# C's rows copied one chunk later, and GpSimd's last product in two signalled halves

### What does this kernel compute?

```python
def selective_scan(u, delta, A, B, C, D):
    def step(h, inp):
        d_t, B_t, C_t, u_t = inp
        dA = jnp.exp(d_t[..., None] * A)
        h = dA * h + (d_t * u_t)[..., None] * B_t[:, None, :]
        y = jnp.einsum('bdn,bn->bd', h, C_t)
        return (h, y)
    ...
    return jnp.moveaxis(ys, 0, 1) + u * D
```

### What does the change do?

ScalarE copies C's rows of part 2 after the decays of chunk 4 instead of chunk 3, and those of part 3 after the decays of chunk 6 instead of chunk 5. GpSimd's product of chunk 6 becomes two instructions, of two states each, each with a signal; TensorE waits for the second signal halfway through its reduction of chunk 6.

```diff
+POOL_PIECES = len(POOL_WEIGHS) + 1
...
         if n in POOL_WEIGHS:
-            pe.wait_ge(s["weighted_pool"], PAST["weighted_pool"] + len(POOL_WEIGHS) * l + POOL_WEIGHS.index(n) + 1)
+            pe.wait_ge(s["weighted_pool"], PAST["weighted_pool"] + POOL_PIECES * l + POOL_WEIGHS.index(n) + 1)
         else:
             pe.wait_ge(s["weighted"], PAST["weighted"] + weighted_before(l, n + 1))
         for j in range(CH):
+            if n == POOL_WEIGHS[-1] and j == CH // 2:
+                pe.wait_ge(s["weighted_pool"], PAST["weighted_pool"] + POOL_PIECES * (l + 1))
             ins = pe.matmul(bank, m.ident, m.work[:, n, j].rearrange("p m t -> p (m t)"),
                             start=False, stop=(part == PARTS - 1 and j == CH - 1))
...
-            if n % 2 and (n + 1) // 2 in COPIED_C:
-                part = (n + 1) // 2
+            if n % 2 == 0 and n // 2 in COPIED_C:
+                part = n // 2
...
-            pool.tensor_tensor(m.work[:, n], m.work[:, n], spread(m.c_rows[:, copied], 2, HALF),
-                               ALU.mult).then_inc(s["weighted_pool"], 1)
+            pieces = (slice(0, CH // 2), slice(CH // 2, CH)) if n == POOL_WEIGHS[-1] else (slice(0, CH),)
+            for some in pieces:
+                pool.tensor_tensor(m.work[:, n, some], m.work[:, n, some], spread(m.c_rows[:, copied, some], 2, HALF),
+                                   ALU.mult).then_inc(s["weighted_pool"], 1)
```

### What does the profiler show before the change?

The page is one execution under the profiler, slowest core; times in us unless marked ns, Lnnn a source line. Parts: engine busy times, 40 slices in busy tenths (PEclk is TensorE's granted clock), DMA queues, the critical chain, the costliest instruction groups (busy, mean ns, idle before and its releaser), DMA issues.

```text
span 368.2 us, 7472 instructions; the slowest of 8 cores (365.6 to 368.2 us)
## 1 busy us (share of the span) xinstructions
PE 303.9 (83%) x3176; PEld 232.5 (63%) x3176; DVE 254.2 (69%) x432; ACT 189.6 (51%) x392; POOL 73.2 (20%) x48
## 2 busy tenths in 40 slices
PE   3999998999789999799999574394896888867885
PEld 2688896987656787565566464232584666856654
DVE  1524866769788758857666999876669865698532
ACT  3432557447553566434435123384397854978441
POOL 0000000004000022000007000000059930699200
PEclk9999999999999999899999655687899999999989
DMA  7999930200036400000020000000000000000000
GB/s 167 284 261 333 276 114 2 99 19 0 4 135 218 130 20 4 0 2 0 3 101 16 5 4 3 0 2 0 0 2 0 1 0 2 2 2 0 0 2 14
DMA packets 9105, 20.48 MB, mean 56 GB/s; under 512 B 2220, under 2 KB 3886, under 8 KB 8176
## 3 DMA queue, kind: packets, MB, share of 16 engines
q1 hardware_dynamic: 9072, 20.00, 17.9%
HBM read 19.87 MB, written 0.13 MB: 54 GB/s over the span
## 4 chain that ended last, share of the span: by engine, by line
PE 50%; DVE 29%; ACT 11%; issue 4%; DMA 3%; POOL 1%; SPq 1%; DVEq 0%; POOLq 0%; ACTq 0%
PE banks L462 10%; DVE group L1587 6%; PE banks L484 5%; PE banks L474 4%; PE banks L524 3%; PE banks L1438 3%; PE banks L512 3%; DMA first<-tok_x 3%; ACT banks L1729 2%; PE banks L588 2%; PE banks L594 2%; ACT group L1252 2%; PE banks L496 2%; DVE kept L861 2%; DVE group L863 2%
## 5 line engine op out<-in xcount | busy, mean ns | idle before, releaser
L1438 PE MATMUL banks<-group,kept 128*128 128x256 f32 x128 | 31.4, 390 | 13.9 <-DVE group L1594 9.9
L462 PE MATMUL banks<-rounded_group 128*128 128x512 f32 x180 | 41.5, 390 | 0.9 <-DVE rounded_group L819 0.9
L462 PEld LDWEIGHTS banks<-rounded_group 128*128 128x128 f32 x180 | 33.7, 188 | 8.4 <-DVE rounded_group L819 1.3
L1587 DVE TENSOR_TENSOR_SCAN group<-banks,group 128x1024 f32<-128x1024 f32 x16 | 36.4, 2283 | 3.5 <-ACT banks L1729 3.5
L1729 ACT ACTIVATE banks<-encoder,kept 128x120 f32<-128x120 f32 x128 | 37.2, 349 | 0.8 <-DVE group L1587 0.8
L1438 PEld LDWEIGHTS banks<-group,kept 128*128 128x128 f32 x128 | 23.2, 189 | 20.8 <-DVE group L1594 12.3
L1536 POOL TENSOR_TENSOR group<-encoder,group 128x1024 f32<-128x1024 f32 (+1 forms) x16 | 35.0, 2218 | 0.3
L819 DVE TENSOR_TENSOR rounded_group<-first,rounded_group 128x512 fp32r<-128x512 f32 x24 | 15.4, 688 | 23.5 <-ACT rounded_group L1140 21.1
L524 PE MATMUL banks<-rounded_group,rounded_first 128*128 128x512 f32 x64 | 21.4, 405 | 1.6 <-ACT rounded_group L1170 1.6
L512 PE MATMUL banks<-kept,group 128*128 128x128 f32 x96 | 17.8, 310 | 5.7 <-DVE group L808 5.7
L808 DVE TENSOR_SCALAR group<-kept 128x256 f32<-128x256 f32 x48 | 16.6, 410 | 8.1 <-ACT kept L1121 8.1
(11 more groups left out here) (215 smaller groups left out, 666.9 us busy)
## 6 DMA issues: line engine op xcount, KB each, us to landing
first<-tok_x SPq DMA_DIRECT2D x16, 256.0 KB, 9.2
first<-tok_w SPq DMA_DIRECT2D x8, 256.0 KB, 6.9
weights<-ffn_w SPq DMA_DIRECT2D x2, 1024.0 KB, 15.0
weights<-mod_w SPq DMA_DIRECT2D x2, 1024.0 KB
first<-mam_in SPq DMA_DIRECT2D x2, 1024.0 KB
encoder<-enc_wqkv SPq DMA_DIRECT2D x2, 768.0 KB
weights<-mla SPq DMA_DIRECT2D x1, 1024.0 KB, 9.6
first<-mam_out SPq DMA_DIRECT2D x2, 512.0 KB
```

Of the source, the lines that this page charges most:

```text
L462: ins = pe.matmul(ps[:, 4 * g + t, :], m.w1_split[:, k % W1_SLOTS, w, t * P:(t + 1) * P], m.x_split[g][:, k % X_SLOTS, x, :], start=(k == ...
L1438: ins = pe.matmul(bank, m.ident, m.work[:, n, j].rearrange("p m t -> p (m t)"), start=False, stop=(part == PARTS - 1 and j == CH - 1))
L1587: v.tensor_tensor_scan(w, flat(ps[:, first:last, :]), w, 0.0, ALU.mult, ALU.add).then_inc(s["scanned"], 1)
```

### How fast was the old version?

| | before |
|---|---|
| time, median of 3 executions | 380.73 us (370.24 to 391.42) |
| the profiled execution's own time | 370.24 us |
| span of its slowest core | 368.2 us (cores: 365.6 to 368.2) |
| TensorE (PE) busy | 303.9 us, 83% |
| VectorE (DVE) busy | 254.2 us, 69% |
| ScalarE (ACT) busy | 189.6 us, 51% |
| GpSimd (POOL) busy | 73.2 us, 20% |
| scans (L1587), 16 | 36.4 us, mean 2283 ns |
| decays (L1729), 128 | 37.2 us, mean 349 ns |
| chain that ended last, scans (L1587) | 6% of the span |

### What was expected?

The prediction took the state space layers to be bound by VectorE's scans, then GpSimd's last product and TensorE's last reductions. Two layers at 1.45 us gave 2.9 us, from 370.24 us to 367.4 us, range 366 to 381.

### What happened to the run time?

Change in run time: -0.72%.

| | before | after |
|---|---|---|
| time, median | 379.71 us (13 executions, 370.24 to 391.42) | 369.01 us (12 executions, 368.05 to 386.66) |
| ratio | | 0.9928, 95% interval 0.9906 to 0.995 |
| the profiled execution's own time | 370.24 us | 369.02 us |
| span of its slowest core | 368.2 us | 367.0 us |
| first scan of layer 1 to the addition that closes layer 2, eight cores | 75.22 to 75.28 us | 72.51 to 72.59 us |

Both medians mix in executions in which some cores ran at a lower granted clock; the ratio leaves those out, and the medians themselves must not be subtracted. The change makes the kernel 0.72% faster, about 2.7 us of 370.24. That is what the layers lose: 75.23 - 72.53 = 2.70 us, alike on every core.

The account below looks back on a forecast made before the run.

Parts of the forecast that it names:

- The copy was in the way of the decays of chunk 6: Second layer, ScalarE: with the copy behind these decays, the scan of chunk 6 starts at 337.9 us instead of 339.12.
- The copy then delays the decays of chunk 7, so that only 0.7 us is left: Second layer: the moved copy holds these decays to about 340.75 us, so chunk 7's scan gains only some 0.7 us.
- The copy of part 2 brings nothing: ScalarE: moving this copy gains nothing, since it only fills a gap of that engine.
- Halves of 1.27 us each: GpSimd's last product: each half costs an estimated 1.27 us, so signals come near 341.9 and 343.2 us, not only at 343.90.
- TensorE adds the first half while it would idle, and the last reduction starts behind VectorE's product, a gain of 1.45 us a layer: Layer's end: second half added by about 344.2 us, last reduction ends near 346.2 instead of 347.67; 1.4 to 1.5 us a layer.
- The end waits for VectorE's last product: Second layer's end: VectorE's product of chunk 7 is done near 344.3 us instead of 344.95, and the last reduction starts then.
- GpSimd's fixed cost and a stretched neighbour eat the gain: Contrary case: GpSimd's per-instruction cost, VectorE's scan and product stretched a microsecond a layer, and late copies; kernel ends at 371 us.
- The predicted time, 367.4 us: Whole kernel: two layers' gain of 2.9 us, counted from the profiled execution's 370.24 us; within 2% given 0.90.

### Why was the prediction right in the stage and wrong in the number?

The main cause of the measured outcome: in ScalarE's program a copy that waited 1.78 us for TensorE stood in front of the decays of chunk 6, and VectorE then waited 1.46 us for these. With the copy of part 3 alone moved behind those decays a layer, from its first scan to the addition that closes it, went from 30.14 to 29.16 us. The halves of GpSimd's last product brought the rest, to 28.79 us. Two layers make 2.7 us, 0.72% of the time. The forecast time, 367.4 us, failed at its base and not in this stage, as the last point below says.

- **The copy was in the way of the decays of chunk 6: right.** Said: the scan of chunk 6 starts at 337.9 us instead of 339.12. Measured 1.17 us earlier, and the wait of VectorE fell from 1.46 to 0.30 us.
- **The copy then delays the decays of chunk 7, so that only 0.7 us is left: right.** Measured 0.69 at VectorE's last product. With the copy behind the decays of chunk 7 too, the two scans ran without a gap.
- **The copy of part 2 brings nothing: right.** With the copy of part 3 late and GpSimd's product whole, a layer took 29.12 to 29.20 us with the copy of part 2 early, and 29.13 to 29.20 us with it late.
- **Halves of 1.27 us each: right within 0.03.** With the halves alone both took 2.49 us together, against 2.34 for the whole. GpSimd's products of 1024 elements took 2.35 us and those of 512 about 1.25 (half of 2.49), so an estimate from these is (2.35 - 1.25) / 512 = 2.15 ns an element and a fixed part near 0.15 us. The Trainium skill, page "GPSIMD Engine Reference", section "Elementwise — side-by-side cycle accounting", gives about 2.6 cycles an element for a tensor_tensor of two inputs, measured on an addition; at the page's 1.2 GHz that is an estimate of 2.17 ns, and this trace agrees.
- **TensorE adds the first half while it would idle, and the last reduction starts behind VectorE's product, a gain of 1.45 us a layer: right in the order, mis-sized by 0.1 us.** Said, for the second layer: VectorE's product done near 344.3, the reduction of chunk 7 from near 344.3 to near 346.2. Measured, on the clock of the kernel before: 344.26, 344.32 and 346.31. The term that was too small is the last reduction itself. The account left it 1.9 us, about half of the 3.72 us of two in a row, and one that TensorE begins after a wait took 1.99. So a layer gained 1.35 us, and two layers 2.7 instead of 2.9. The first half was also added later than said, as at 341.9 us TensorE was still busy with the reduction of chunk 5 (340.66 + 1.99 = 342.65 in the kernel before), but the end does not hang on it.
- **The end waits for VectorE's last product: right, by a narrow margin.** From the end of this product to the closing addition it was 3.88 or 3.89 us on every core and in both layers, in the changed kernel and with the halves alone. It was 4.55 to 4.57 in the kernel before and 4.20 to 4.29 with the copies late and the product whole, where GpSimd's product came later. With the copy of part 3 behind the decays of chunk 7 VectorE's last product came 0.48 us earlier and the layer gained 0.11 us, so GpSimd and TensorE stand close behind.
- **GpSimd's fixed cost and a stretched neighbour eat the gain: did not come.** Two halves cost 0.15 us more than the whole product, the scans took 36.4 us before and after, and VectorE's last product 1.22 us in both.
- **The predicted time, 367.4 us: the step that failed.** It subtracted the sum of 2.9 us from 370.24 us, the profiled execution, while the time before stood as 380.73 us. Set against that median, 367.4 promises 3.5%, and no term of the sum carries more than 0.8%. The sum from the median gives 380.73 - 2.9 = 377.8 us; the number that goes with the evidence is the ratio, 1 - 2.9 / 370.24 = 0.992, against a measured 0.9928. The base was also the lowest of the thirteen executions of before, the next being 370.66 and 371.15 us, and the profiled execution of the changed kernel took 369.02 us although its layers had lost the 2.7 us: its slowest core reached the first layer's scans 1.63 us later. The median of the changed kernel, 369.01 us, lay in the stated range, and within 2% had been given 0.90.

### What carries over to other kernels?

For each small instruction in an engine's program, look at what it waits for, not at what it costs: a copy of 0.6 us that waited for its input made the decays behind it start 1.2 us late, and moving it one place gave 1 us a layer, while the same move of its twin gave nothing because VectorE did not wait there. Before adding the gains of two changes, work out for each engine when it is done, and look at the latest: here 0.99 and 0.67 us alone made 1.35 together, because the copy's move brings GpSimd's last product forward by 0.99 us but VectorE's, which comes last once the halves are in, by 0.69 only. A chain that follows one engine does not show that another is level with it. And when the times before spread by more than the gain, forecast the ratio, and name the base that the sum is taken from.

### What did the runs show of the hardware?

- Times of one kernel differ more between executions and chips than this change moves them, but the time of this stage hardly differs between the cores of a profile. The lowest time of the kernel before was 370.24 us beside the changed kernel and 375.16 us on the chip where the two parts were run alone. Its layers took 30.14 to 30.16 us on all eight cores of its profile, at mean granted clocks from 0.928 to 0.952 over the span. From 260 to 350 us, which hold these layers, the clock was 0.99 to 1.00 of the higher level, 2.4 GHz, on every core; from 200 to 260 us, ahead of them, it was 0.63 to 0.74. With the copies late the layers took 29.13 to 29.20 us at mean clocks from 0.909 to 0.933 over the span. A gain of this size is read from the stage more surely than from the times.
- A reduction of eight matmuls (128x256, f32) took 1.99 us where TensorE began it after a wait, and two of them in a row 3.72 us, so the second of a row adds 1.73 us. The ends of matmuls are modelled in these profiles.
- Splitting a GpSimd product of 1024 elements in two cost 0.15 us (2.49 against 2.34 us), far less than the 1.09 us by which its first signal came earlier.
